# Four PSUM banks for the down products of a gated feed-forward stage

### What does this kernel compute?

```python
def _L1_ffn_ref(input, SU_ug, SU_dp, Wscale_ug, Wscale_dp, W_up, W_gate, W_down):
    ...
    x = fwht(x * SU_ug) / SCALE
    x_up = x @ W_up.T * (Wscale_ug[:INTER] * SCALE)
    x_gate = x @ W_gate.T * (Wscale_ug[INTER:] * SCALE)
    x = jax.nn.silu(x_gate) * x_up
    x = fwht(x * SU_dp) / SCALE
    x = x @ W_down.T * (Wscale_dp * SCALE)
    return x.reshape(input.shape)
...
x = x + _L1_ffn_ref(_layernorm(x, axis=-1), ...)
```

### What was edited?

From step LAST = 3 on, the four down tiles of a step go to four banks, the two of down_ps and the two of turn_ps. From step 4 on TensorE waits for the addition of the tile four before, no longer two before. Step 3 has the new banks with the old wait; steps 0 to 2 stay as they were. VectorE reads from the bank that was written.

```diff
+        def down_bank(s, t):
+            return down_ps[t % 2] if s < LAST else (down_ps + turn_ps)[t]
...
                 for t in range(NT):
-                    pe.wait_ge(down_free, s * NT + t + 1)
+                    pe.wait_ge(down_free, s * NT + t + 1 - (0 if s < B else 2))
                     for n, (w, m) in enumerate(PRODUCTS):
-                        last = pe.matmul(down_ps[t % 2][:, :], z_split[w][:, b % 2, t * P:(t + 1) * P],
+                        last = pe.matmul(down_bank(s, t)[:, :], z_split[w][:, b % 2, t * P:(t + 1) * P],
                                          split[m][i][:, 2 * KD * P:WCOLS], start=(n == 0), stop=(n == 2))
...
                     dve.wait_ge(down_filled, s * NT + t + 1 + 2 * NT)
-                    dve.tensor_tensor(x_res[:, b * NT + t, :], x_res[:, b * NT + t, :], down_ps[t % 2][:, :],
+                    dve.tensor_tensor(x_res[:, b * NT + t, :], x_res[:, b * NT + t, :], down_bank(s, t)[:, :],
                                       ALU.add).then_inc(down_free, 1)
```

### Where does the old version spend its time?

How to read it: one execution, slowest core, us unless ns; L and a number is a source line. 1 busy time by engine, 2 the same in 40 slices (tenths; PEclk the granted TensorE clock), 3 DMA queues, 4 the chain that set the end, 5 groups by cost and what they waited for, 6 DMA issues and landing times. The chain is left out here.

```text
span 1997.3 us, 25282 instructions
## 1 busy us (share of the span) xinstructions
PE 1859.9 (93%) x8708; PEld 1337.1 (67%) x8708; DVE 1315.6 (66%) x2725; ACT 989.0 (50%) x2084; POOL 853.6 (43%) x577
## 2 busy tenths in 40 slices
PE   5899879996798899899999999999899999999999
PEld 2444434453574677688878877887677777777776
DVE  7988999897605676678777887887544333433443
ACT  5888878885621455456555555565321212121121
POOL 0456565663010445455665575557222222322221
PEclk7999999998898899999999999999999999999999
DMA  5413121313723356455546555545101010100002
GB/s 170 122 53 95 51 81 52 94 57 112 296 81 104 120 179 182 124 153 169 149 132 185 155 147 169 165 132 184 54 16 32 17 32 16 32 16 20 28 0 85
DMA packets 84269, 202.95 MB, mean 102 GB/s; under 512 B 9648, under 2 KB 35504, under 8 KB 77360
## 3 DMA queue, kind: packets, MB, share of 16 engines
q1 hardware_dynamic: 82224, 194.19, 32.1%
q10 hardware_dynamic: 1920, 7.14, 1.0%
HBM read 119.77 MB, written 31.20 MB: 76 GB/s over the span
## 5 line engine op out<-in xcount | busy, mean ns | idle before, releaser
L1463 POOL TENSOR_SCALAR x_expo<-x_expo,x_rsums 128x512 f32<-128x512 f32 x256 | 400.8, 1572 | 369.1 <-DVE x_rsums L1738 367.6
L1634 ACT ACTIVATE x_expo<-x_score_ps,x_neg_max 128x512 f32<-128x512 f32 x256 | 176.4, 689 | 209.9 <-DVE x_neg_max L1733 209.8
L1994 POOL TENSOR_TENSOR f_z_low<-f_z,f_z_high 128x512 fp32r<-128x512 f32 x64 | 82.9, 1296 | 439.6 <-ACT f_z_high L2119 439.6
L2194 DVE SCALAR_TENSOR_TENSOR f_z<-f_up_ps,f_scale_now,f_silu 128x512 f32<-128x512 f32 x64 | 48.1, 751 | 305.0 <-PE f_up_ps L2043 304.8
L378 PEld LDWEIGHTS g_turn_ps<-ident,g_expo 128*128 128x128 f32 x1024 | 116.8, 146 | 161.3 <-DVE g_probs_t L585 123.1
L1812 DVE TENSOR_TENSOR x_probs_low<-x_turn_ps,x_probs_high 128x512 fp32r<-128x512 f32 x256 | 176.2, 689 | 56.3 <-ACT x_probs_high L1669 55.4
L476 ACT ACTIVATE g_expo<-g_expo,g_neg_max 128x512 f32<-128x512 f32 x256 | 182.7, 714 | 50.3 <-DVE g_neg_max L644 49.8
L378 PE MATMUL g_turn_ps<-ident,g_expo 128*128 128x128 f32 x1024 | 166.7, 291 | 34.6 <-DVE g_probs_t L585 31.4
L1570 PE MATMUL x_out_ps<-x_o_now,x_latent_high 128*128 128x512 f32 x512 | 192.7, 417 | 4.3 <-DVE x_res L1826 2.3
L1733 DVE TENSOR_REDUCE x_neg_max<-x_score_ps 128x1 f32<-128x512 f32 x256 | 169.6, 684 | 33.2 <-PE x_score_ps L1480 31.9
L585 DVE COPY g_probs_t<-g_turn_ps 128x512 f32<-128x512 f32 x256 | 174.7, 683 | 24.7 <-PE g_turn_ps L378 23.3
(11 more groups left out here) (267 smaller groups left out, 4102.4 us busy)
## 6 DMA issues: line engine op xcount, KB each, us to landing
x_k_stack<-x_made SPq DMA_DIRECT2D x128, 256.0 KB, 4.9
x_o_now<-o_split SPq DMA_DIRECT2D x24, 1024.0 KB, 5.1
g_neigh<-score_rows SPq DMA_DIRECT2D x64, 256.0 KB, 3.1
x_q_stack<-x_made SPq DMA_DIRECT2D x128, 128.0 KB, 2.3
x_w_now<-w_split SPq DMA_DIRECT2D x24, 640.0 KB, 4.1
o_split<-x_o_now SPq DMA_DIRECT2D x8, 1024.0 KB, 8.1
f_raw<-in_up_gate SPq DMA_DIRECT2D x16, 512.0 KB, 3.7
w_split<-x_w_now SPq DMA_DIRECT2D x8, 640.0 KB, 4.7
```

Source lines behind the costliest of these rows:

```text
L1463: pool.tensor_scalar(expo[:, n % NE, :], expo[:, n % NE, :], rsums[:, n % 8:n % 8 + 1], None, ALU.mult).then_inc(probs_ready, 1)
L1634: act.activation(expo[:, n % NE, :], score_ps[n % 2][:, :], ACT.Exp, bias=neg_max[:, n % 8:n % 8 + 1], accum_out=sums[:, n % 8:n % 8 + 1]) ...
```

### How fast was the old version?

| | before |
|---|---|
| median of 3 runs | 1996.64 us (1994.03 to 1996.97) |
| profiled execution, time / span | 1999.18 us / 1997.3 us |
| PE busy, share of the span | 1859.9 us, 93% |
| DVE busy, share of the span | 1315.6 us, 66% |
| PE, busy tenths in 40 slices | 5899879996798899899999999999899999999999 |
| PEclk, granted clock in tenths | 7999999998898899999999999999999999999999 |
| down matmuls (L2054, one of the three kinds) | 256, 423 ns each; idle before 10.0 us, 4.8 us of it ended by x_res L2201 |
| additions to x_res (L2201) | 256, 685 ns each |

### What was expected?

The prediction took TensorE to bound the last stage, the gated network; removing a 0.40 us stall in 60 groups takes off 24 us, giving 1972.5 us, between 1967 and 1979 (faster 0.94, same 0.04, slower 0.02).

### Faster or slower?

The kernel now needs 1.3% less time.

The changed kernel takes 1971.91 us (median of 4 runs, 1969.11 to 1973.85) against 1996.81 us (4 runs, 1994.03 to 1997.39): a ratio of 0.9873, 95% interval 0.9859 to 0.9887. (The ratios in this text are estimated from all the runs of both kernels. They are not the quotients of the two medians, but each quotient lies inside its interval.) The profiled execution has a span of 1969.0 us, before 1997.3.

The account below looks back on a forecast made before the run.

Parts of the forecast that it names:

- TensorE bounds the stage: Last stage, the gated network: TensorE busy digit nine in nearly every slice, one row group after another, 8.70 us a step.
- 0.40 us a step, 60 steps, 24 us: Third down tile of each group: two matmul steps take 0.86 us in place of 0.46; that stall goes in 60 groups.
- The fourth tile finds its bank free: Down products before the change: after the third tile's stall of 0.40 us, the fourth tile does not wait for its bank.
- VectorE's additions keep up: Gated stage: four additions of 0.66 to 0.69 us each match tiles every 0.68 us, several microseconds spare before the next gating product.
- The clock as the way to the slower side: Gated stage: TensorE without pauses granted 6% less clock, 8.30 us becoming 8.83, kernel about 2004 us; slower given 0.02.
- The first addition is late because VectorE does the gating product first: Down products: the first tile's addition starts only after VectorE's gating product, at 1708.94, so the third tile stalls 0.40 us.

### Why was the prediction right?

The main cause is one wait of TensorE in each step of the gated stage. With two banks, a down tile could only start once the tile two before it had been added to the residual. From the first matmul of a tile to the moment its addition had freed the bank took 1.65 us in the step that was read (1708.02 to 1709.67 in the trace of before) and 1.68 in the mean of 58 steps; two tiles of three matmuls at 0.23 us take 1.38. So TensorE stood about 0.30 us at the third tile, and lost another 0.11 behind it, as the next matmul came 0.34 us later in place of 0.23. With the shorter wait the step fell from 8.703 to 8.283 us, 25.2 us over 60 steps; the medians fell by 24.9 us, from 1996.81 to 1971.91. With four banks but the old wait nothing was gained: 1996.08 us against 1992.27 for the kernel before, a ratio of 1.0008 (0.9995 to 1.0021), and an unchanged step of 8.704 us. With three banks and a wait for the tile three before, the kernel took 1968.19 us, a ratio of 0.9872, as with four (0.9873): three tiles last 2.05 us, longer than the 1.68.

That the time came within 0.6 us of the forecast's 1972.5 is in part luck: two sets of runs of the kernel before had medians of 1996.81 and 1992.27 us, 4.5 apart. The size of the gain was not luck, as the step shows.

Point by point:

- TensorE bounds the stage, and what its pauses cost goes straight to the end: right. Its matmul rows cover the stage without a gap after the change, 482.00 of 482.00 us from step 5 on.
- 0.40 us a step, 60 steps, 24 us: right, and a little small. It was read from two distances between matmuls of one step; over 58 steps the step itself fell by 0.420, and these two distances by 0.41.
- The fourth tile finds its bank free, so one wait a step is all: right but for a trifle. Before the change its first weight load stood about 0.16 us for an addition in 15 of 58 steps, but the matmul behind it still came 0.23 us after the one ahead.
- VectorE's additions keep up and nothing new waits: right. In the step shown of the changed kernel two additions take 1.28 us and the next two 1.39, and the idle time of the down products (weight loads and matmuls) that an addition ended fell from 39.0 us (88 times) to none in the steps that were changed.
- The clock as the way to the slower side: it did not come. In the steps that were changed the granted clock was 1.00 before and after, though TensorE no longer paused. The slices at eight tenths of the clock that the forecast pointed to lie between about 450 and 700 us, in earlier stages.
- The first addition is late because VectorE does the gating product first: wrong in the main, without harm to the sum, since the stall itself was read from TensorE. With the product moved behind the additions and two banks kept, the first addition started only 0.04 us sooner in the mean (0.45 us after the start of its tile's last matmul, 0.49 with the product in front), the third tile's weight load still stood 0.59 us in the step shown, the step fell by 0.03 us to 8.674, and the kernel took 1998.15 us against 1992.27. The product ends when the tile is about filled, so nearly all of the delay is the length of the loop: three matmuls, the end of the last one, the addition, the handing over.

### What carries over to other kernels?

Count the banks of a rotating PSUM buffer from the loop: the time from a tile's first matmul to the release of its bank, divided by a tile's time on TensorE, rounded up (here 1.68 / 0.69 = 2.4, so three). In this case an engine that was 98% busy by its rows still lost 5% of its step, since the rows overlap; measure the distance between starts and the step, and look for a pause that repeats. Banks that an earlier phase no longer needs are a free way to close it, but it is the wait that has to be shortened: banks with the old wait did nothing.

### What did the runs show of the hardware?

A weight load held by a semaphore cost more than its wait. After the load was released at 1709.67 us, the following matmul came 0.34 us after the one before it, not 0.23; the mean over 58 steps is the same 0.34. No run here shows where these 0.11 us go.

With the gating product moved behind the additions, TensorE's granted clock at the end of the kernel fell from 1.00 to 0.52, about its lower level of 1.2 GHz, after a pause of 3.44 us, and matmuls that had been 0.23 us apart came 0.42 us apart. It had been at 1.00 for the 550 us before. The pauses of the kernel before, about 0.4 us a step, left the clock at 1.00.

A pause did not decide it alone. At the entry of the gated stage, ahead of the change, TensorE waits 2.07 us in all five traces. The clock then fell for a few microseconds in two of them (the changed kernel, and the one with the gating product behind the additions) and stayed at 1.00 in three. No run here shows what made the difference. Five microseconds just after that wait, in the changed kernel (columns: stretch, length, busy time and instructions of PE, PEld, DVE, ACT and POOL, granted clock, DMA share, GB/s):

```profile
1425.00:1430.00 5.00, 5.00 (x17) 3.92 (x16) 2.26 (x7) 1.88 (x2) 0.00 (x0) 0.66 0.91 304
```

The same in the kernel before:

```profile
1430.00:1435.00 5.00, 5.00 (x24) 4.14 (x23) 2.80 (x8) 1.97 (x2) 0.00 (x0) 1.00 0.89 294
```
